# Five reorderings in the batch loop of a decoder layer: score halves around the values product, maxima around the division, and the orders of value placing, residual and copies

### What does this kernel compute?

```python
# 1: gated linear attention
k = elu(k * sigmoid(xn @ gate_w + gate_b)) + 1;  q = elu(q) + 1
attn = (q @ k.T) * tril
x = x + (attn @ v) / (sum(q * cumsum(k)) + 1e-6)
# 2: cross attention, 16 heads of 16, 120 context rows
p = softmax(q2 @ k2.T / 4)          # per head
x = x + (p @ v2) @ Wo.T + bo
# 3: mixture of 8 experts, 2 per row, and a shared expert
hs = silu(xn @ w1s) * (xn @ w3s)
x = x + hs @ w2s + routed(xn)
```

### Which lines change?

The same work in another order, in six places. On TensorE the first half of the head scores stands ahead of the values product and the second half right behind it; and the second shared product is split, with its second half between the transposes of `z2` and the projection of them. On VectorE the placing of the values and the first maxima stand ahead of the division and the second maxima right behind it; `residual3` stands ahead of `mask`; and `shared_mult` ahead of `place`. On ScalarE the copy of `z2` stands ahead of `router_exp`.

```diff
 # ScalarE, turn
                 if has3:
                     shared_tanh(l)
+                if has1:
+                    z2_copy(i)
+                if has3:
                     router_exp(l)
                 if has1:
-                    z2_copy(i)
                     q2_scale(i)
 # TensorE
-            def shared_up(b, bank, w0, done):
+            def shared_up_a(b):
                 pe.wait_ge(w13s_hi_s, 1)
                 pe.wait_ge(x3l_s, b + 1)
                 pe.wait_ge(exp_s, KC * 2 * (b + 2 if not isinstance(b, int) else min(b + 2, B)) - 1)
-                split_project(bank, w13s_hi, w13s_lo, w0).then_inc(done, 1)
+                split_project(EE, w13s_hi, w13s_lo, 0).then_inc(a_p, 1)
+
+            def shared_up_b(b, m):
+                pe.wait_ge(exp_s, KC * 2 * (b + 2 if not isinstance(b, int) else min(b + 2, B)) - 1)
+                i = split_project(FF, w13s_hi, w13s_lo, D, (m,))
+                if m == KC - 1:
+                    i.then_inc(b_p, 1)
 # TensorE, turn
                 if has1:
                     ctx_turn(i)
+                if has2:
+                    head_scores(j, 0)
                 if has3:
                     head_values(l)
                 if has2:
-                    head_scores(j, 0)
+                    head_scores(j, 1)
                 if has1:
                     gate_proj(i)
...
                     k2_proj(i)
                     k_proj(i)
-                if has2:
-                    head_scores(j, 1)
                 if has3:
                     out_proj(l)
...
                 if has3:
-                    shared_up(l, EE, 0, a_p)
+                    shared_up_a(l)
                     logits(l)
-                    shared_up(l, FF, D, b_p)
+                    shared_up_b(l, 0)
                 if has1:
                     z2_turn(i)
+                if has3:
+                    shared_up_b(l, 1)
+                if has1:
                     q2_proj(i)
 # VectorE, turn
-                if has3:
-                    soft_divide(l)
                 if has2:
                     v_place(j)
                     soft_max(j, 0)
+                if has3:
+                    soft_divide(l)
+                if has2:
+                    soft_max(j, 1)
                 if more1:
                     moments1(i + 1)
                 if has1:
                     k_gated(i)
                 if has2:
-                    soft_max(j, 1)
                     max_split(j)
...
-                if has1:
-                    mask(i)
                 if has4:
                     residual3(i - 3)
                 if has1:
+                    mask(i)
                     residual1(i)
                     moments2(i)
...
                     shared_gate(l)
+                    shared_mult(l)
                     place(l)
-                    shared_mult(l)
```

More of the change, by code:

```diff
@@ L925, in project_rows, with split_project @@
                 return i
-            def split_project(bank, w_hi, w_lo, c0):
+            def split_project(bank, w_hi, w_lo, c0, chunks=range(KC)):
                 steps = [(c, w, x) for c in range(KC) for w, x in ((w_hi, xn_hi), (w_hi, xn_lo), (w_lo, xn_hi))]
-                for m in range(KC):
+                for m in chunks:
                     for k, (c, w, x_) in enumerate(steps):
@@ L1508, in turn @@
                 j, l = i - 1, i - 2
+                if has2:
+                    v_place(j)
+                    soft_max(j, 0)
                 if has3:
@@ L1511, in turn @@
                 if has2:
-                    v_place(j)
-                    soft_max(j, 0)
+                    soft_max(j, 1)
                 if more1:
```

### What did one profiled run look like?

How to read it: one execution, slowest core, us unless ns; L and a number is a source line. 1 busy time by engine, 2 the same in 40 slices (tenths; PEclk the granted TensorE clock), 3 DMA queues, 4 the chain that set the end, 5 groups by cost and what they waited for, 6 DMA issues and landing times.

```text
span 833.5 us, 19670 instructions
## 1 busy us (share of the span) xinstructions
PE 708.5 (85%) x5826; PEld 572.2 (69%) x5827; DVE 552.1 (66%) x1444; ACT 340.5 (41%) x784; POOL 350.6 (42%) x494
## 2 busy tenths in 40 slices
PE   4588999999999999999999999885499999999900
PEld 3476777776777777767777777653388888888700
DVE  1455686785776877857758767655477777777646
ACT  2365564435435444354353443431044444444300
POOL 5233344444554454445544544423234444444410
PEclk9898999999999999999999999989699999999955
DMA  9600020012021021120210211334433333333179
GB/s 289 228 20 19 1 71 33 27 69 75 19 94 63 31 94 37 57 80 21 88 69 25 94 41 35 114 112 156 106 92 97 96 98 99 99 101 97 53 253 351
DMA packets 47980, 75.06 MB, mean 90 GB/s; under 512 B 5669, under 2 KB 32047, under 8 KB 47952
## 3 DMA queue, kind: packets, MB, share of 16 engines
q1 hardware_dynamic: 36000, 52.62, 19.6%
q0 software_dynamic: 6576, 16.95, 5.5%
q10 hardware_dynamic: 5376, 5.12, 1.9%
HBM read 46.19 MB, written 29.53 MB: 91 GB/s over the span
## 4 chain that ended last, share of the span: by engine, by line
PE 72%; DVE 12%; DMA 6%; issue 5%; ACT 2%; POOL 1%; DVEq 0%; ACTq 0%; SPq 0%; POOLq 0%
PE bank L1229 12%; PE bank L916 7%; PE bank L923 7%; PE quad L1229 6%; DVE o_t L1406 6%; PE quad L932 6%; PE bank L932 5%; PE quad L1071 4%; PE bank L1095 3%; DMA w_raw<-rows_out 3%; PE bank L996 3%; PE bank L940 2%; PE quad L1051 2%; PE bank L1237 2%; PE bank L950 2%
## 5 line engine op out<-in xcount | busy, mean ns | idle before, releaser
L897 POOL DMA_INDIRECT rows_out<-ek,dest_i x72 | 70.4, 978 | 111.2 <-DVE ek L1647 62.9
L575 ACT ACTIVATE p_full<-quad 120x1024 f32<-120x1024 f32 x64 | 62.0, 1021 | 78.2 <-PE quad L1075 78.2
L828 POOL DMA_INDIRECT rows_in<-xs,pos_cur x64 | 64.3, 1005 | 47.2 <-ACT xs L595 32.6
L1406 DVE RECIPROCAL o_t<-bank 128x512 f32<-128x512 f32 x16 | 53.7, 3358 | 28.0 <-PE bank L1095 28.0
L679 ACT ACTIVATE th<-bank 128x256 f32<-128x256 f32 x72 | 27.7, 384 | 108.3 <-PE bank L1229 108.3
L1391 DVE TENSOR_REDUCE mx<-quad 128x16 f32<-128x1920 f32 x32 | 68.9, 2152 | 3.0 <-PE quad L1051 3.0
L1637 DVE SCALAR_TENSOR_TENSOR gate<-th,bank 128x256 f32<-128x256 f32 x72 | 30.3, 421 | 51.1 <-ACT th L679 51.1
L1229 PE MATMUL bank<-w_hi,xe_hi 128*128 x144 | 58.8, 408 | 0.3 <-DVE xe_lo L1625 0.3
L1229 PE MATMUL bank<-w_lo,xe_hi 128*128 x144 | 57.4, 398 | 0.0
L1229 PE MATMUL bank<-w_hi,xe_lo 128*128 x144 | 57.3, 398 | 0.0
L932 PE MATMUL bank<-xn_hi,self_hi 128*128 128x256 f32 x180 | 56.2, 312 | 0.1
(11 more groups left out here) (210 smaller groups left out, 2151.9 us busy)
## 6 DMA issues: line engine op xcount, KB each, us to landing
xe<-rows_in SPq DMA_DIRECT2D x72, 128.5 KB
w_raw<-rows_out SPq DMA_DIRECT2D x16, 512.0 KB, 6.1
lo_part<-in_w SPq DMA_DIRECT2D x12, 512.0 KB, 3.9
lo_dram<-lo_part SPq DMA_DIRECT2D x12, 512.0 KB, 2.7
x_all<-in_x SPq DMA_DIRECT2D x16, 256.0 KB, 3.7
w_sb<-in_w SPq DMA_DIRECT2D x1, 4096.0 KB, 15.3
w_lo<-lo_dram SPq DMA_DIRECT2D x2, 2048.0 KB, 8.6
out<-x_all ACTq DMA_DIRECT2D x16, 256.0 KB, 6.2
```

Source lines behind the costliest of these rows:

```text
L575: act.activation(p_t[:, h0:h0 + 2 * HR, :], quad[0:S, g:g + 2, :].rearrange("s g (e t) -> s (g e) t", e=HR), ACT.Exp).then_inc(exp_s, 1)
L828: g.indirect_dma_start(out=rows_in[:], out_offset=bass.IndirectOffsetOnAxis(ap=pos_cur[:, j, k:k + 1], axis=0), in_=xs[:, j, k, :], in_off ...
L897: g.indirect_dma_start(out=rows_out[:], out_offset=bass.IndirectOffsetOnAxis(ap=dest_i[:, s:s + 1], axis=0), in_=ey[:, s, :], in_offset=No ...
L1406: dve.reciprocal(o_t[:], half(DD)).then_inc(rec_s, 1)
```

### What were the times without the change?

| | before |
|---|---|
| time, median of 3 runs | 834.03 us |
| profiled execution: its own time | 835.27 us |
| its span | 833.5 us |
| PE busy | 708.5 us (85%) |
| PEld busy | 572.2 us (69%) |
| DVE busy | 552.1 us (66%) |
| POOL busy | 350.6 us (42%) |
| ACT busy | 340.5 us (41%) |
| PE busy from 370 to 405 us, in the loop | 32.91 of 35.00 us, at granted clock 1.00 |

### What did the forecast say?

TensorE was taken to set the loop's pace; 2.8 us of new wait less 1.8 gained is 1.0 us a turn, 14 us over some 14 turns, less about 1 us in draining: 847 us, 839 to 853 in 8 cases of 10.

### Did it help?

Change in run time: +4.4%.

The changed kernel takes 871.0 us (median; 869.3 to 873.1) against 834.2 us (the kernel before, with a fourth run to its three): a ratio of 1.044, with a 95% interval of 1.041 to 1.047. It is slower by 36.8 us. The profiled execution has a span of 867.7 us, 34.2 us over that of before. Lines have moved: what was L1051 (head scores), L1095 (values product), L932 (split products), L1385 (placing), L1391 (maxima), L1406 (reciprocal) and L1505 (`residual3`) is now L1053, L1097, L934, L1396, L1402, L1417 and L1516.

The account below looks back on a forecast made before the run.

Parts of the forecast that it names:

- TensorE sets the pace in the loop: In the loop a turn takes 33.26 us, with only three visible TensorE waits, 2.1 us in all.
- a new wait stands behind the values product: TensorE stands still after the values product through placing (0.48 us) and maxima (2.15 us), with signals about 2.8 us a turn.
- the change takes away three waits, 1.8 us a turn: TensorE's loop waits shrink: about 0.7 of 1.0 us for `residual3`, 0.7 for the `z2` copy, 0.4 for `v_pad`.
- the sum is the wait less the gains: In the loop, 2.8 us added less 1.8 gained is 1.0 us a turn, 14 us over some 14 full turns.
- the likeliest time was 847 us: Whole kernel: 14 us lost over the full turns, 1 us or so given back in the draining turns, making 847 us.
- 1 us of gain was forecast: In the turns that drain the loop, `shared_mult` ahead of `place` gives back 1 us or so.
- The way to the other side that was named: Slack elsewhere leaves half the new stall showing, all 1.8 us gained: turns 0.4 us shorter, near 828 us; faster 0.11.

### Why was the prediction right in its direction and missed the size?

The forecast was 847 us, with 839 to 853 as its range, and slower by over 0.3% with a chance of 0.83. The time was 871.0 us: slower, but by 36.8 us instead of 13.

**The main cause** of the loss is one place: the change moved TensorE's second score half, which needs the first maxima, to right behind the values product, and left VectorE's placing of the values ahead of those maxima. The placing waits for the values product, the maxima do not. So TensorE stands still for 2.68 us a turn, and in about two turns of three its clock falls to half behind that. With only placing and maxima exchanged on VectorE the kernel takes 816.0 us instead of 871.0; the kernel before took 834.5 beside it. With the reordering of scores, placing, maxima and division alone, without the four other orders, it takes 902.8 us.

**That TensorE sets the pace in the loop, and that a new wait stands behind the values product: right.** Forecast was a wait of about 2.8 us a turn (placing, maxima and signals); the trace has 2.68.

**That the change takes away three waits, 1.8 us a turn: right in kind, somewhat small.** All three are gone but for 0.2 us. At full clock a turn takes 33.78 us instead of 33.26. A wait of 2.68 us added and a net of 0.52 leave 2.16 us gained, not 1.8; the waits of TensorE that went explain 1.9 of it. The four orders that have nothing to do with the scores (the split shared product, the copy of `z2`, `residual3` and `shared_mult`) gain 19.7 us by themselves (814.8 us against 834.5).

**That the sum is the wait less the gains: this step failed.** "Sum: 2.8 less 1.8 is 1.0 us a turn" takes the matmuls to be as fast as before; the clock had no term in it. In the loop of the kernel before, the granted clock was 1.00 and no wait that came in every turn was over 1.0 us. Behind the new 2.68 us of idleness it fell to 0.50 in most turns, for several us of dense work. The second score half then took up to 1.98 us instead of 1.09 and the gate projection up to 2.86 instead of 1.62, so that turns took up to 36.69 us, 35.2 on average. With the idle stretch filled by 20 matmuls a turn whose result nobody reads, the wait itself untouched, the clock stayed at 1.00, a turn took 33.79 us and the kernel 847.7 us. The 23.3 us between that and 871.0 are the clock's, the larger part of the loss; the two kernels were timed on different occasions, and the kernel before took 835.9 and 834.2 us beside them, so this size is good to about 2 us. The Trainium skill, "TensorE: Matmul & The Clock Gate", in its section "HAM oscillation — how this bites in real kernels", describes the like for another kernel, whose waits are for DMA: a wait in each pass of a loop returns TensorE to half clock, so that each pass begins slow. This trace agrees, with 0.50 behind the wait, though not in every turn: behind about one wait in three the clock stayed at 1.00.

**That the likeliest time was 847 us:** the filled kernel's 847.7 us shows what the change costs at full clock, but the terms of the sum were not right one by one. Between the span of the filled kernel's profiled execution, 847.5 us, and the 833.5 us of before lie 14.0 us. In the last 13 of the 15 intervals from one placing of the values to the next it lost 0.5 us each, 6.7 us together, where 1.0 each was forecast; the other 7.3 us lie in the turns that fill and drain the loop, where 1 us of gain was forecast. Of these, 3.3 us are lost by the third placing: the first placing came 0.7 us earlier, but the two intervals behind it took 2.6 and 1.5 us more than before, as the wait for the maxima stands in these turns as well, while the loop's gains are not all there yet. The other 4.0 us are lost behind the last placing. There TensorE waited 5.7 us for the division instead of 2.8, and 13.4 us instead of 10.3 for the first rows of the routed tiles (`xe`). It waited 1.2 us less for the maxima, and 0.9 less for the product of `shared_mult`, which is the 1 us that was forecast. Why the routed rows came later was not followed up. So that the filled kernel meets the forecast of 847 us to within 1 us is luck: the turns cost half of what was forecast, and the start and the end made up for it.

**The way to the other side that was named,** half of the wait taken up by slack, did not occur. The wait stands in every turn in full length.

**What the order of the score halves is worth.** With the maxima ahead of the placing and the halves around the values product, the kernel takes 816.0 us; with the halves where they had been, 814.8 us. The intervals of their ratios to the kernel before (0.976 to 0.981 and 0.975 to 0.979) overlap. So this order brings nothing that could be measured even without its fault: it saves the 0.4 us wait for `v_pad` and takes one of 0.4 us for the reciprocal.

### What carries over to other kernels?

Where two engines meet in program order, ask of each instruction that is moved up not only what it needs but what stands in front of that on the other engine: an instruction that waits for a late event holds up all that follow, even those whose input has long been ready. When a change puts an idle stretch of some us into a loop in which TensorE was dense, allow for matmuls at half clock behind it as well; here that cost more (23 us) than the wait did net of all gains (12 to 13.5 us). And time a bundle of reorderings in parts: here four of the moves gained 19.7 us and the rest hid it.

### What did the runs show of the hardware?

- Idle stretches of 2.6 to 2.7 us were enough for the granted clock to fall from 1.00 to 0.50, but not each time. Of three such stretches in a row in the changed kernel, the one at 290 us was followed by matmuls at full speed, the one at 324 us by over 6 us of slow ones (0.50 and 0.55 granted), the one at 360 us by some 4 us of them (0.61 and 0.59 on average). The turns took 33.78, 36.69 and 35.33 us, over and over in that order. In the kernel with the reordering of scores, placing, maxima and division alone, a turn takes 37.54 us and the turns are alike instead, with a clock of 0.95 on average over every 35 us. No run here shows what decides whether the clock falls.
- Matmuls whose result nobody reads kept the clock at 1.00, and with them the kernel is 23 us faster than without (847.7 against 871.0 us). They write to a part of a bank whose content nothing reads any more, behind a wait for the last copy out of it. To take the idle stretch away is worth more: 816.0 us.
- The view of waits gives the idle time, not what it does to the clock: from 100 to 560 us the waits of TensorE that recur in every turn sum to 37.7 us after the change (34.9 and 2.8), a mere 9.9 more than the 27.8 of before (13.2, 9.5 and 5.1). Most of the rest was in the matmuls' own durations: TensorE was busy for 725.6 us instead of 708.5 with the same 5826 matmuls.
